# Two scan loops of an alignment stage: one semaphore for both producers, and the one-column shuffle moved

**Profiler page.** One profiled execution on the slowest core, in us unless ns is written; L12 is line 12 of the kernel. 1 busy time (PEld: TensorE's weight loads), 2 busy tenths in 40 slices (PEclk: granted clock), 3 DMA queues, 4 the chain that ended last, 5 costly groups with the idle time before them and its releaser, 6 DMA issues. The chain is left out here.

```text
span 3514.0 us, 42418 instructions
## 1 busy us (share of the span) xinstructions
PE 2915.0 (83%) x14688; PEld 1704.4 (49%) x14688; DVE 2094.2 (60%) x3775; ACT 1432.1 (41%) x2057; POOL 1009.3 (29%) x612
## 2 busy tenths in 40 slices
PE   6999999999998468869978799899879960089989
PEld 3555555555553353369942333333369940044457
DVE  4555565555551334567745688778567748843366
ACT  2444444444443334435624255454535630022264
POOL 2565565565565330036500000000026510001100
PEclk7999999999999778979979799999979975589999
DMA  1000000000002340035520000000035610001060
GB/s 34 5 7 1 6 6 0 6 6 0 6 2 48 119 136 10 27 137 217 192 67 1 13 4 3 4 5 1 4 136 216 216 62 5 5 15 36 24 240 25
DMA packets 73733, 179.78 MB, mean 51 GB/s; under 512 B 20315, under 2 KB 47963, under 8 KB 65640
## 3 DMA queue, kind: packets, MB, share of 16 engines
q0 software_dynamic: 19824, 112.37, 9.0%
q1 hardware_dynamic: 50824, 64.73, 6.0%
q10 hardware_dynamic: 2928, 0.63, 0.1%
HBM read 144.69 MB, written 31.48 MB: 50 GB/s over the span
## 5 line engine op out<-in xcount | busy, mean ns | idle before, releaser
L651 POOL TENSOR_TENSOR A_key_sums<-A_key_sums,A_probs 128x1024 f32<-128x1024 f32 (+1 forms) x224 | 527.2, 2373 | 227.2 <-ACT A_probs L552 227.2
L552 ACT ACTIVATE A_probs<-A_banks 128x512 f32<-128x512 f32 (+1 forms) x576 | 329.7, 597 | 385.0 <-PE A_banks L473 382.7
L601 DVE TENSOR_REDUCE A_part_max<-A_banks 128x1 f32<-128x367 f32 x768 | 354.0, 532 | 159.6 <-PE A_banks L394 158.2
L1959 DVE TENSOR_REDUCE F_part_max<-F_banks 128x1 f32<-128x512 f32 x512 | 324.7, 683 | 56.3 <-PE F_banks L1812 53.5
L1905 ACT ACTIVATE F_probs<-F_banks 128x1024 f32<-128x1024 f32 x256 | 248.9, 1022 | 249.8 <-PE F_banks L1858 249.7
L422 PE MATMUL A_banks<-A_probs,A_v_tok 128*64 128x512 f32 x1152 | 278.7, 605 | 0.0
L471 PE MATMUL A_banks<-A_q_one,A_k_one 128*128 128x512 f32 (+1 forms) x576 | 256.4, 445 | 25.0 <-ACT A_probs L552 21.9
L394 PE MATMUL A_banks<-A_k_one,A_q_one 128*128 128x368 f32 x768 | 229.9, 382 | 6.8 <-ACT A_v_tok L532 6.4
L473 PE MATMUL A_banks<-A_q_two,A_k_two 128*128 128x512 f32 (+1 forms) x576 | 227.8, 395 | 0.0
L853 POOL MEMSET F_ones_n<- 128x256 f32 x1 | 0.3, 312 | 730.5 <-POOLq L115 730.5
L394 PEld LDWEIGHTS A_banks<-A_k_one,A_q_one 128*128 128x128 f32 x768 | 147.1, 192 | 94.8 <-DVE A_part_max L601 58.6
(11 more groups left out here) (616 smaller groups left out, 6281.1 us busy)
## 6 DMA issues: line engine op xcount, KB each, us to landing
Hm_staged<-in_H_w SPq DMA_DIRECT2D x6, 1024.0 KB, 5.9
H_phi<-in_H_w SPq DMA_DIRECT2D x5, 1024.0 KB, 5.4
H_w<-in_H_w SPq DMA_DIRECT2D x5, 1024.0 KB, 6.9
moe_in_B<-A_zeros SPq DMA_DIRECT2D x1, 3855.0 KB
B_tile_in<-moe_in_B SPq DMA_DIRECT2D x15, 257.0 KB, 2.7
A_wqkv<-in_A_wqkv SPq DMA_DIRECT2D x8, 384.0 KB, 3.1
slots<-Hm_staged SPq DMA_DIRECT2D x6, 512.0 KB
g_x<-in_x SPq DMA_DIRECT2D x4, 512.0 KB, 5.7
```

What stands on the lines that cost most here:

```text
L552: act.activation(probs[0:kw, j, kt % RING, blk * BLK:(blk + 1) * BLK], ps[0:kw, half % 3, :], ACT.Exp, scale=1.0 / 8.0).then_inc(s["exp_re ...
L601: dve.tensor_reduce(part_max[:, i // 3, i % 3:i % 3 + 1], ps[:, MAX_BANKS[i % 3], 0:PIECE], AX.X, ALU.max).then_inc(s["piece_max"], 1)
L651: pool.tensor_tensor(key_sums[0:kw, j, :], before, probs[0:kw, j, kt % RING, :], ALU.add).then_inc(s["summed"], 1)
L1959: op = dve.tensor_reduce(part_max[:, maximum_at(hd, qt), kb:kb + 1], bank, AX.X, ALU.max)
```

**Old kernel.**

| what | value |
|---|---|
| median of 3 executions | 3515.36 us (3512.62 to 3522.15) |
| span of the profiled execution | 3514.0 us |
| VectorE busy, whole span | 2094.2 us (60%) |
| forward loop, 2896.0 to 2968.4 us: VectorE busy of 72.40 us | 56.98 us |
| table operations between the loops, 2968.4 to 2994.9 us: VectorE busy of 26.50 us | 26.24 us |
| backward loop, 2994.9 to 3088.5 us: VectorE busy of 93.60 us | 76.98 us |
| TensorE busy in the forward loop, in the backward loop | 0.00 us, 3.75 us |

**Computes.**

```python
def row_step(prev_row, d_row):
    first = d_row[0] + prev_row[0]
    def col_step(left, inp):
        d_ij, up, diag = inp
        r = d_ij + jnp.minimum(jnp.minimum(up, left), diag)
        return (r, r)
    _, rest = lax.scan(col_step, first, (d_row[1:], prev_row[1:], prev_row[:-1]))
    ...
def _align_one(small, large):
    D = _pairwise_euclidean(small, large)
    R = _dtw_cost(D)
    i_idx, j_idx, valid = _backtrack(R, T_small, T_large)
    contrib = small[i_idx] * valid[:, None].astype(small.dtype)
    expanded = jnp.zeros((T_large, d), dtype=small.dtype).at[j_idx].add(contrib)
    return expanded
```

**Change tried.** In both loops the one-column shuffle is issued one place later: behind the minimum in the forward loop, behind the product in the backward loop. The two instructions whose results the scan needs add to one semaphore, and the scan is preceded by a single wait for the sum instead of two waits. Nothing of the arithmetic changes, and the number of VectorE instructions that compute is the same.

```diff
@@ forward loop @@
-                dve.stream_shuffle(total[:, n + 1, 0:1], total[:, n, W:W + 1], from_left).then_inc(s["edge_ready"], 1)
-                dve.tensor_tensor(above[:, n, :], total[:, n, 1:], total[:, n, 0:W], ALU.min).then_inc(s["above_ready"], 1)
-                dve.wait_ge(s["edge_ready"], n + 1)
-                dve.wait_ge(s["above_ready"], n + 1)
+                dve.tensor_tensor(above[:, n, :], total[:, n, 1:], total[:, n, 0:W], ALU.min).then_inc(s["wave_fed"], 1)
+                dve.stream_shuffle(total[:, n + 1, 0:1], total[:, n, W:W + 1], from_left).then_inc(s["wave_fed"], 1)
+                dve.wait_ge(s["wave_fed"], 2 * n + 2)
                 dve.tensor_tensor_scan(total[:, n + 1, 1:], above[:, n, :], cost_wave[:, n, :], initial=total[:, n + 1, 0:1],
                                        op0=ALU.min, op1=ALU.add).then_inc(s["row_ready"], 1)
@@ backward loop @@
-                dve.stream_shuffle(path[:, n, W:W + 1], path[:, n + 1, 0:1], from_right).then_inc(s["back_edge"], 1)
                 dve.tensor_tensor(leaving[:, :], path[:, n + 1, :], turn[:, n + 1, :], ALU.mult).then_inc(s["leaving_ready"], 1)
+                dve.stream_shuffle(path[:, n, W:W + 1], path[:, n + 1, 0:1], from_right).then_inc(s["back_fed"], 1)
                 dve.wait_ge(s["leaving_ready"], i + 1)
                 dve.scalar_tensor_tensor(out=enter[:, :], in0=leaving[:, 0:W], scalar=0.0, in1=leaving[:, 1:W + 1],
-                                         op0=ALU.max, op1=ALU.is_gt).then_inc(s["enter_ready"], 1)
-                dve.wait_ge(s["back_edge"], i + 1)
-                dve.wait_ge(s["enter_ready"], i + 1)
+                                         op0=ALU.max, op1=ALU.is_gt).then_inc(s["back_fed"], 1)
+                dve.wait_ge(s["back_fed"], 2 * i + 2)
                 dve.tensor_tensor_scan(path[:, n, W - 1::-1], left[:, n, W:0:-1], enter[:, ::-1],
                                        initial=path[:, n, W:W + 1], op0=ALU.mult, op1=ALU.add).then_inc(s["path_ready"], 1)
```

More of the change, by code:

```diff
@@ L2040, in align_stage @@
         names = """ctx_squared norm_ps norm_ready rest_ready sums_ready prod_ps dist2_ready dist_ready cost_ready wave_filled
-                   hi_ready lo_ready edge_ready above_ready row_ready ends_set end_loaded move_ready
-                   back_edge leaving_ready enter_ready path_ready out_ps x_added"""
+                   hi_ready lo_ready wave_fed row_ready ends_set end_loaded move_ready
+                   leaving_ready back_fed path_ready out_ps x_added"""
         s = {n: sc.sem(n) for n in names.split()}
```

**After the run.** Run time went down by 0.52%.

The kernel now takes 3494.64 us (median of 4 executions, 3491.30 to 3497.05) against 3513.99 us before (4 executions, 3512.02 to 3522.15): 19.35 us less. The ratio is 0.9948, with a 95% interval of 0.9936 to 0.9959, which is 14.4 to 22.5 us less. The span of the profiled execution went from 3514.0 to 3490.4 us.

The account below looks back on a forecast made before the run. The prediction took both loops for one dependent chain on VectorE, each nanosecond per step counting 92 times. Forward 5 us and backward 12 us sum to 17 us, 3498 us; it predicted 3499 us, 3491 to 3509 eight times in ten.

Parts of the forecast that it names:

- one dependent chain on VectorE: Both loops: no other engine works in the forward loop, what follows waits for the backward loop; each nanosecond counts 92 times.
- The price of the wait: Ahead of the scan: waiting for two semaphores gives a 0.10 us gap, for one 0.04; removing the second saves 0.06 us.
- The order in the forward loop: Forward loop: minimum first, shuffle overlapping it, single wait; step from 0.76 to 0.69 to 0.71 us, saving about 0.055, 5 us overall.
- The order in the backward loop: Backward loop: shuffle leaves the path (0.07 us), second wait goes (0.06); 0.13 us a step, 12 us over 92 steps.
- A shuffle that cannot overlap the operation ahead of it: Both loops: shuffle's mask load might wait; forward gain nil, backward nearer 0.1 us, 3506 us; no chance of its own given.
- A gap of 0.10 that belongs to the scan itself: Both loops, with shuffle wholly serial: about 0.1 us more per step, some 20 us, 3535 us; slower was given 0.05.

**Why the prediction was right, and where a step of it was not.**

**The main cause.** The kernel became faster because the wait ahead of each scan that was met last no longer stands as an instruction of its own. The kernel before, with the two waits ahead of each scan merely written in the other order, had the gap ahead of the scans fall from 0.10 to 0.04 us, and its two loops took 152.3 us instead of 164.1: 11.8 of the 16.6 us that the loops gave in the changed kernel (147.5 us). Its median was 3500.80 us against 3510.44 for the kernel before on the same chip. The rest is the backward shuffle, which left the path (5.8 us over the steps), less what the new order cost in the forward loop (1.1 us).

**What bounds the stage.** The prediction took both loops for one dependent chain on VectorE, in which every nanosecond of a step counts 92 times. The trace bears it out: the loops became 16.6 us shorter, and the stretch from their end to the end of the program stayed at 425.9 us (425.6 before).

**The price of the wait: the size was nearly right, the reason too wide.** The prediction read a gap of 0.10 ahead of the scan, against 0.04 ahead of an operation with one wait, as the price of "the second wait", 0.06 us. Its size is 0.07: with one semaphore and the shuffle still first, the steps became 0.070 and 0.069 us shorter. But a second wait has no price as such. With the shuffle moved and both waits kept, the forward step was 0.706 us, that of the changed kernel. A spare wait, for a transfer long over, was added ahead of each scan of the changed kernel: written ahead of the needed wait, so that the needed one stood alone, it made the backward step 0.952 us; written behind it, so that the spare one stood alone, 0.884 us, as without it. The price is paid only where the stand-alone wait is the last to be met. This is the step that failed: two waits were counted, and which of them was an instruction of its own, and when it was met, was not asked. By that reading the forward loop with both waits and the new order would have kept the 0.06 us; it lost them.

**The order in the forward loop.** The prediction said that the order matters too, and made 0.69 to 0.71 us a step of order and wait together, 0.055 us less. The step became 0.706 us, 0.058 less. Yet beside the single wait the order has no share in that: with one semaphore and the shuffle still first the step was 0.694 us, so moving the shuffle cost 0.012. The terms show why. The shuffle started 0.15 behind the minimum's start, not 0.13, and ended at 0.29, not 0.27; in the order of before, with the shuffle in front, the pair ended at 0.07 + 0.21 = 0.28. Exchanging the two leaves it no shorter. The wait alone gave 0.070, and 0.070 less 0.012 is the 0.058: that the forward sum came so close is luck, as a price taken too small and a cost of the order counted as about nothing nearly cancel. Either half of the change is enough in this loop: the new order with both waits kept also gave 0.706 us, as the wait that stands alone is then met before the shuffle ends.

**The order in the backward loop.** The prediction let the shuffle leave the path there, for 0.07 us, and with the wait came to 0.13 us a step. Measured were 0.133 (1.017 to 0.884), of which the order gave 0.064 and the wait 0.069: with one semaphore and the shuffle still first the step was 0.948. Here the mechanism was as predicted.

**The rivals.** A shuffle that cannot overlap the operation ahead of it would have left 3506 us: it starts 0.07 us before that operation's record ends, mask load included. A gap of 0.10 that belongs to the scan itself, with a shuffle that overlaps neither neighbour, would have made 3535 us: the same scan with the same two waits, written the other way round, started 0.03 to 0.04 us behind its input, and the shuffle overlapped.

**The sum.** 17 us were predicted, 12 backward and 5 forward; the loops gave 12.1 and 4.5 us between their first and last scans. The median fell by 19.35 us, with an interval of 14.4 to 22.5 us, to 3494.64 us where 3499 (3491 to 3509) was predicted. What lies beyond 16.6 us is within the interval, and the profiled pair places it ahead of the stage, where nothing was changed; the prediction has no term for it.

**What to carry to other kernels.**

Where an instruction waits for two semaphores, find out which of the two waits becomes a separate instruction, and let that one be the wait that is met first; here the wait written first was carried by the instruction, so the one that comes last belongs first. That alone, without touching a semaphore, brought 11.8 us in 184 short steps; one semaphore for both producers gave the same 11.8 us and leaves only one wait to place. In a chain of operations of 0.1 to 0.3 us, look at gaps between records as well as at durations, and move a short operation only into time that waits already: here the shuffle behind the product saved 0.064 us a step, and behind the minimum, with a single wait, it cost 0.012.

**What the runs showed of the hardware.**

A wait that stands alone and is met last delays the instruction behind it by 0.07 us, although the instruction's own wait was met long before. The trace's records of the lone waits show where the time lies (medians of the 21st to the 92nd step). In the kernel before, the wait starts 0.039 us behind the end of the instruction that it waits for, takes 0.021, and the scan starts 0.045 behind it: 0.104 us. A scan that carries the last wait itself starts 0.035 us behind. With the two waits written the other way round, the lone wait is over while the minimum or the comparison still runs, and the scan again starts 0.036 us behind that. The Trainium skill, "Perfetto Trace Analysis", section "Identifying Dependency Chains", says that an instruction that waits on several engines may get EventSemaphore instructions ahead of it for the additional conditions. The trace agrees, and shows it for two producers on the same engine: 184 such instructions went with the change.

The Trainium skill, "Perfetto Trace Analysis", section "Per-engine timelines", draws an engine's instruction as waiting in a queue of its own while the sequencer already reads on, and a sequencer-only instruction as holding the sequencer until its wait is met and it has executed; only then is the next instruction fetched and decoded. The trace agrees with that order: a lone wait met early is recorded up to 0.28 us before the end of the last operation ahead of the scan (the spare wait, written last, in the forward loop), and behind one met last the scan starts after another 0.045 us. What fills these 0.045 us no row shows: that it is the time to bring up the scan is argued, while the rule by position and the 0.07 us are shown.

The changed kernel still pays this in some of the first steps of the forward loop, where the minimum waits for a chunk of costs and for the last row. Timeline of VectorE around the end of those steps:

```profile
2901.97 0.34 DVE L2169 TENSOR_TENSOR_SCAN G_total<-G_above,G_total,G_cost_wave 64x64 f32<-64x64 f32 x1
2902.41 0.22 DVE L2166 TENSOR_TENSOR G_above<-G_total 64x64 f32<-64x64 f32 x1
...
2902.74 0.34 DVE L2169 TENSOR_TENSOR_SCAN G_total<-G_above,G_total,G_cost_wave 64x64 f32<-64x64 f32 x1
2903.12 0.22 DVE L2166 TENSOR_TENSOR G_above<-G_total 64x64 f32<-64x64 f32 x1
```

With two waits the minimum starts 0.10 behind the scan, from the next step on, with one, 0.04. Here the row's wait is written last, so it stands alone, and it is met last. Fifteen steps have both waits, but only seven show this gap of 0.10; in the other eight it is 0.15 to 0.89 us, and the trace puts the end of the wait down to the arriving chunk. So it is worth an estimate of 0.5 us (7 x 0.07); exchanging those two waits was not tried.

A small thing beside it: the minimum took 217 ns (median) at the head of a step and 207 ns behind a shuffle that was still under way; no run here shows why.
